# Node stage of a graph layer: normalising one round later, with other places for the squares

### What does this kernel compute?

```python
# row, col = edges; x: (50000, 256)
h = jnp.concatenate([x[row], x[col]], axis=-1)
msgs = jax.nn.silu(h @ W1.T + b1) @ W2.T + b2
agg = jax.ops.segment_sum(msgs, row, num_segments=n_nodes)
agg = agg / (cnt + 1e-08)
gi = agg @ w_ih.T + b_ih
gh = x @ w_hh.T + b_hh
i_r, i_z, i_n = jnp.split(gi, 3, axis=-1)
h_r, h_z, h_n = jnp.split(gh, 3, axis=-1)
r = jax.nn.sigmoid(i_r + h_r)
z = jax.nn.sigmoid(i_z + h_z)
n = jnp.tanh(i_n + r * h_n)
x_new = (1.0 - z) * n + z * x
y = gamma * (x_new - mean(x_new)) / jnp.sqrt(var(x_new) + 1e-05) + beta
out = _layernorm(x + y, axis=-1)          # (v - mean) / sqrt(var + 1e-05)
```

### Which lines change?

ScalarE normalises block t-4 in round t, not t-3. The shifted rows `resid` therefore get four buffers, and VectorE waits for the result of four blocks back before it overwrites one. The store follows the normalising, and a round is added at the end. On ScalarE the squares of the state (first norm) move from behind the first part of the high x to a place ahead of the first gates, and the squares of the result (second norm) from behind the second high x to a place ahead of the second gates. On VectorE the variances move from behind the second low x to a place ahead of the second reset. The first 6 rounds, not 4, stand outside the loop.

```diff
@@ -946,7 +946,7 @@
         cand = sb("cand", [P, 2, ROWS, D], F32)
         new = sb("new", [P, 2, ROWS, D], F32)
         x_beta = sb("x_beta", [P, 2, ROWS, D], F32)
-        resid = sb("resid", [P, 2, ROWS, D], F32)
+        resid = sb("resid", [P, 4, ROWS, D], F32)
         result = sb("result", [P, 2, ROWS, D], F32)
         squares = sb("squares", [P, 2, ROWS, D], F32)
         sum1 = sb("sum1", [P, 2, ROWS], F32)
@@ -1005,7 +1005,7 @@
             return peeled is None or 0 <= peeled - behind < blocks
 
         def steps(engine, step):
-            turns(engine, step, 4, blocks - 4, blocks + 3, UNROLL)
+            turns(engine, step, 6, blocks - 4, blocks + 4, UNROLL)
 
         block = ctx.enter_context(nc.Block())
 
@@ -1030,8 +1030,8 @@
                     load(t.at(1), P)
                 if live(peeled, -2):
                     load(t.at(2), last_parts if peeled == blocks - 3 else P)
-                if live(peeled, 3):
-                    store(t.at(-3), last_parts if peeled == blocks + 2 else P)
+                if live(peeled, 4):
+                    store(t.at(-4), last_parts if peeled == blocks + 3 else P)
 
             steps(sp, step)
             sp.wait_ge(stored[0], 16 * ((blocks + 1) // 2))
@@ -1061,7 +1061,7 @@
                 if live(peeled, 1):
                     difference(t.at(-1))
                     gate_difference(t.at(-1))
-                if peeled is None or peeled >= 2:
+                if peeled is None or 2 <= peeled < blocks + 3:
                     root(t)
 
             steps(pool, step)
@@ -1098,14 +1098,14 @@
 
             def square_result(t):
                 act.wait_ge(less2_set, t.n + 1)
-                squares_of(1, resid[:, t.slot], less2[:, t.slot], spread[:, t.at(3).slot, 1]).then_inc(squared2_set, 1)
+                squares_of(1, resid[:, t.slot4], less2[:, t.slot], spread[:, t.at(3).slot, 1]).then_inc(squared2_set, 1)
 
             def normalise(t):
                 act.wait_ge(shift_set, t.n + 1)
                 if not t.below(2):
                     act.wait_ge(stored[t.slot], 16 * t.use2)
                 for j in range(ROWS):
-                    ins = act.activation(result[:, t.slot, j], resid[:, t.slot, j], ACT.Identity,
+                    ins = act.activation(result[:, t.slot, j], resid[:, t.slot4, j], ACT.Identity,
                                          bias=shift[:, t.slot, j:j + 1], scale=rstd[:, t.at(3).slot, 1, j:j + 1])
                 ins.then_inc(result_set, 1)
 
@@ -1115,23 +1115,24 @@
                     high_x(t, 1)
                 if live(peeled, 1):
                     tanh(t.at(-1))
+                if peeled == 2:
+                    act.wait_ge(spread_clear, 1)
+                if peeled is None or 3 <= peeled < blocks + 3:
+                    act.wait_ge(var_set, t.n - 2)
+                if live(peeled, 2):
+                    square_state(t.at(-2))
                 if live(peeled, 0):
                     gates(t, 0)
                 if live(peeled, -1):
                     high_x(t.at(1), 0)
-                if peeled == 2:
-                    act.wait_ge(spread_clear, 1)
-                if peeled is None or peeled >= 3:
-                    act.wait_ge(var_set, t.n - 2)
-                if live(peeled, 2):
-                    square_state(t.at(-2))
+                if live(peeled, 3):
+                    square_result(t.at(-3))
                 if live(peeled, 0):
                     gates(t, 1)
                 if live(peeled, -1):
                     high_x(t.at(1), 1)
-                if live(peeled, 3):
-                    square_result(t.at(-3))
-                    normalise(t.at(-3))
+                if live(peeled, 4):
+                    normalise(t.at(-4))
 
             steps(act, step)
 
@@ -1228,10 +1229,10 @@
 
             def scale(t):
                 dve.wait_ge(less1_set, t.n + 1)
-                if not t.below(2):
-                    dve.wait_ge(result_set, t.n - 1)
+                if not t.below(4):
+                    dve.wait_ge(result_set, t.n - 3)
                 for j in range(ROWS):
-                    ins = dve.scalar_tensor_tensor(out=resid[:, t.slot, j], in0=new[:, t.slot, j],
+                    ins = dve.scalar_tensor_tensor(out=resid[:, t.slot4, j], in0=new[:, t.slot, j],
                                                    scalar=less1[:, t.slot, j:j + 1], in1=gamma_ps,
                                                    op0=ALU.add, op1=ALU.mult)
                 ins.then_inc(scaled_set, 1)
@@ -1240,7 +1241,7 @@
                 dve.wait_ge(scaled_set, t.n + 1)
                 dve.wait_ge(x_beta_set, t.n + 1)
                 for j in range(ROWS):
-                    ins = dve.scalar_tensor_tensor(out=resid[:, t.slot, j], in0=resid[:, t.slot, j],
+                    ins = dve.scalar_tensor_tensor(out=resid[:, t.slot4, j], in0=resid[:, t.slot4, j],
                                                    scalar=rstd[:, t.slot, 0, j:j + 1], in1=x_beta[:, t.slot, j],
                                                    op0=ALU.mult, op1=ALU.add, accum_out=sum2[:, t.slot, j:j + 1])
                 ins.then_inc(resid_set, 1)
@@ -1274,17 +1275,17 @@
                     add_sums(t, 1)
                 if live(peeled, 1):
                     add_beta(t.at(-1))
+                if peeled is None or 2 <= peeled < blocks + 3:
+                    variances(t, peeled)
                 if live(peeled, 0):
                     reset(t, 1)
                 if live(peeled, -1):
                     low_x(t.at(1), 1)
-                if peeled is None or peeled >= 2:
-                    variances(t, peeled)
                 if live(peeled, 1):
                     update(t.at(-1))
                 if live(peeled, 0):
                     add_mean(t)
-                if peeled is None or peeled >= 2:
+                if peeled is None or 2 <= peeled < blocks + 3:
                     dve.wait_ge(rstd_set, t.n - 1)
                 if live(peeled, 3):
                     turn_shift(t.at(-3))
```

### What did one profiled run look like?

How to read it: one execution, slowest core, us unless ns; L and a number is a source line. 1 busy time by engine, 2 the same in 40 slices (tenths; PEclk the granted TensorE clock), 3 DMA queues, 4 the chain that set the end, 5 groups by cost and what they waited for, 6 DMA issues and landing times.

```text
span 2725.3 us, 48214 instructions
## 1 busy us (share of the span) xinstructions
PE 2222.1 (82%) x13972; PEld 1910.9 (70%) x13972; DVE 2028.8 (74%) x5181; ACT 1414.7 (52%) x3399; POOL 1406.2 (52%) x950
## 2 busy tenths in 40 slices
PE   4567689999999999986487888878887878788873
PEld 2244478999899998976476776667676667666763
DVE  5977755566566656653288888888888888888896
ACT  1144433333333333331157777777777777777776
POOL 1022245777777777775234444444444444444444
PEclk9999989999999999997799888988898989898886
DMA  8999997777777777776645555555555555555552
GB/s 330 393 393 395 395 392 195 139 141 143 137 138 144 141 136 140 143 132 112 125 170 193 193 191 191 192 192 192 192 192 192 192 192 192 192 192 192 192 193 72
DMA packets 144901, 542.93 MB, mean 199 GB/s; under 512 B 16612, under 2 KB 18918, under 8 KB 132366
## 3 DMA queue, kind: packets, MB, share of 16 engines
q1 hardware_dynamic: 97826, 414.04, 40.1%
q0 software_dynamic: 47040, 128.49, 25.3%
HBM read 259.66 MB, written 282.80 MB: 199 GB/s over the span
## 4 chain that ended last, share of the span: by engine, by line
DVE 27%; issue 12%; ACT 10%; PE 1%; DVEq 1%; ACTq 0%; POOL 0%; DMA 0%; POOLq 0%
ACT squares L1091 7%; DVE resid L1243 6%; DVE rz L1204 5%; DVE new L1222 5%; DVE resid L1234 5%; DVE nxt_lo L1194 2%; ACT nxt_hi L1078 2%; DVE cand L1213 1%; DVE cand L1208 1%; DVE var_eps L1254 1%; DVE less L1227 1%; DVE shift L1258 1%; PE nrz_ps L1163 0%; PE h_ps L1164 0%; DVEq L1202 0%
## 5 line engine op out<-in xcount | busy, mean ns | idle before, releaser
L404 POOL DMA_INDIRECT xe<-in_x_dram,gidx x392 | 393.4, 1004 | 168.4 <-issue 144.6
L1050 POOL TENSOR_TENSOR new<-x_in,cand 128x1024 f32<-128x1024 f32 x98 | 232.6, 2373 | 429.4 <-ACT cand L1082 429.4
L416 POOL DMA_INDIRECT sums<-total,sidx x196 | 313.5, 1600 | 152.5 <-DMA sums<-total,sidx 58.1
L1147 PE MATMUL turn_ps<-ident,x_in 128*128 128x128 f32 x784 | 150.4, 324 | 274.7 <-DVE nxt_lo L1194 246.8
L1108 ACT ACTIVATE result<-resid,shift,rstd 128x256 f32<-128x256 f32 x392 | 203.9, 591 | 304.8 <-DVE shift L1258 304.8
L518 ACT ACTIVATE sig<-hid_ps 128x512 f32<-128x512 f32 x98 | 58.6, 598 | 548.3 <-PE hid_ps L680 548.3
L1163 PE MATMUL nrz_ps<-hh_hi,nxt_hi 128*128 128x512 f32 x784 | 332.1, 424 | 0.0
L1163 PE MATMUL nrz_ps<-hh_hi,nxt_lo 128*128 128x512 f32 x784 | 328.4, 419 | 0.0
L1163 PE MATMUL nrz_ps<-hh_lo,nxt_hi 128*128 128x512 f32 x784 | 326.2, 416 | 0.0
L1058 POOL TENSOR_TENSOR rstd<-var_eps,minus_half 128x8 f32<-128x8 f32 x99 | 172.5, 1742 | 291.0 <-DVE var_eps L1254 290.9
L1147 PEld LDWEIGHTS turn_ps<-ident,x_in 128*128 128x128 f32 x784 | 105.5, 164 | 309.3 <-DVE nxt_lo L1194 276.9
(11 more groups left out here) (177 smaller groups left out, 7071.6 us busy)
## 6 DMA issues: line engine op xcount, KB each, us to landing
sums<-fill SPq DMA_DIRECT2D x131, 1152.0 KB, 5.8
g_in<-sums SPq DMA_DIRECT2D x97, 1536.0 KB, 7.5
x_in<-in_x_dram SPq DMA_DIRECT2D x97, 512.0 KB, 3.6
out_dram<-result SPq DMA_DIRECT2D x97, 512.0 KB, 3.0
xe<-in_x_dram,gidx POOLq DMA_INDIRECT x392, 3.7
sums<-total,sidx POOLq DMA_INDIRECT x196, 6.0
g_in<-sums SPq DMA_DIRECT2D x1, 1008.0 KB
xe<-in_L_gnn_w_hh_dram SPq DMA_DIRECT2D x1, 768.0 KB, 5.7
```

The costliest lines, as they stand in the source:

```text
L404: pool.indirect_dma_start(out=xe[:, t.slot4, j, :], out_offset=None, in_=x[:, :], in_offset=bass.IndirectOffsetOnAxis(ap=gidx[:, t.slot4, ...
L416: pool.indirect_dma_start(out=sums[:, :], in_=total[:, t.total_slot, tile, :], in_offset=None, out_offset=bass.IndirectOffsetOnAxis(ap=sid ...
L1050: pool.tensor_tensor(new[:, t.slot], x_in[:, t.slot4], cand[:, t.slot], ALU.subtract).then_inc(diff_set, 1)
L1147: ins = pe.transpose(turn_ps[:, k, jj * P:(jj + 1) * P], x_in[:, t.slot4, 2 * h + jj, k * P:(k + 1) * P], ident[:])
```

### What were the times without the change?

| what | value |
|---|---|
| time, median of 3 runs | 2728.14 us (2724.2 to 2729.04) |
| profiled execution, its own time and its span | 2727.07 us, 2725.3 us |
| granted TensorE clock, mean of the span; of 1600 to 2600 us | 0.921; 0.90 |
| busy from 1600 to 2600 us (all of it node stage) | PE 810.60, DVE 894.89, ACT 732.78, POOL 475.84 us |

### What was predicted before the run?

VectorE was taken to set the node stage's pace. 94 steady rounds x 1.21 us = 114 us less, about 4 us gained in the drain, 4 us given back at the gates: 2614 us from 2728, range 2600 to 2645.

### Did it help?

Slower: a run takes 7.3% more time than it did.

| | time, median | ratio to before, 95% interval |
|---|---|---|
| before, same chip | 2727.55 us | |
| after | 2928.01 us (2922.57 to 2928.6) | 1.0732 (1.0714 to 1.0751) |

The account below looks back on a forecast made before the run.

Parts of the forecast that it names:

- What bounds the stage: Node stage: VectorE sets the pace at 13.70 us a round; its only regular wait, for ScalarE's squares, is 1.21 us.
- That ScalarE's wait for the shift goes and tanh starts earlier: ScalarE, node stage: its 3.09 us wait for the shift goes; tanh starts about 2 us before VectorE's round begins.
- No work is added: Whole change: resid's slots cost no time, and the extra round drains in ScalarE's idle time at the end.
- The gain itself: VectorE's wait ahead of the variances goes because the squares are done earlier: 94 steady rounds x 1.21 us, 114 us less.
- The rival named: TensorE, working 11.1 us a round, would need 13.7 at clock 0.73: 2728 us again; within 0.2% 0.03, slower 0.02.

### Why was the prediction wrong?

The main cause: VectorE and GpSimd collide. With the late normalising, ScalarE's tanh starts as soon as its input is there, about 2 us earlier against VectorE's round than before, and with it GpSimd's two operations on 1024 elements per partition. In the kernel before they started beside VectorE instructions that read one operand from PSUM, the memory of the names ending in `_ps`:

```profile
2002.80 1.04 ACT L1082 ACTIVATE cand<-cand 128x1024 f32<-128x1024 f32 x1
...
2003.76 1.64 DVE L1234 SCALAR_TENSOR_TENSOR resid<-new,less,rows_ps 128x256 f32<-128x256 f32 x4
...
2003.92 2.37 POOL L1050 TENSOR_TENSOR new<-x_in,cand 128x1024 f32<-128x1024 f32 x1 [4.10 <-ACT cand L1082]
...
2005.92 0.68 DVE L1194 TENSOR_TENSOR nxt_lo<-turn_ps,nxt_hi 128x512 fp32r<-128x512 f32 x1
...
2006.37 2.40 POOL L1054 TENSOR_TENSOR new<-new,rz 128x1024 f32<-128x1024 f32 x1
```

Tanh's input, VectorE's sum, is ready here at 2000.71 us, but ScalarE normalises first and reaches tanh at 2002.80. (`rows_ps` is gamma, kept in PSUM.) In the changed kernel GpSimd starts at the last of the four instructions of the residual, which adds `x_beta` to the scaled rows. That instruction, and the small mean of the second norm behind it (`less`), have all their operands in SBUF, the other on-chip memory, and each stands still until the running GpSimd instruction ends: in one round 2.66 us where 0.48 us was usual, and 2.23 us where 0.17 us was. The mean is held in 96 of 98 rounds, the residual in 74. Over the run the two cost 158.3 + 195.5 = 354 us more, against 119 us of removed waiting. With one more wait, which holds GpSimd until that mean is done, both instructions took their own times again and the changed kernel took 2580.39 us against 2716.86 us of the kernel before on the same chip.

Point by point:

- **What bounds the stage.** Right: VectorE's instructions and its one wait for ScalarE's squares, 1.21 us a round. After the change that wait was 2.9 us in the whole run, where it had been 122.3 us.
- **That ScalarE's wait for the shift goes and tanh starts earlier.** Right, and it was counted as pure gain. The prediction did not ask what tanh releases, which is GpSimd's subtraction, nor what VectorE would be doing at that moment.
- **"No work is added", and so 114 us less, 94 rounds without their wait.** This is the step that failed. The sum took VectorE's instructions at their durations of before, though their neighbours in time had moved. Per round it left out about 158.3/98 = 1.6 us at the residual and 195.5/98 = 2.0 us at the mean. VectorE's whole busy time rose by 327.6 us, the 354 us less some 26 us in which its other instructions were shorter or overlapped more. Its waits ahead of the variances fell by 119.4 us, and 11.7 us of idle time fell away in which no wait was recorded, which makes +196.5 us; the span grew by 201.6 us.
- **The gain itself.** Its mechanism was right and its size a little too small: with the collision taken away the kernel ran 136 us under the kernel before, where 114 us were forecast. With the normalising alone moved, and the squares and variances left in place, the wait was still 118.5 us, so their move is needed for the gain. The traces account for the 22 us above the forecast: with the added wait the waits ahead of the variances fell by 118.9 us (122.3 to 3.4), and VectorE's busy time by 18.5 us (2028.8 to 2010.3), though its instructions took the same times one by one: they overlap more.
- **The rival named, that TensorE takes over if its granted clock falls from 0.90 to 0.73.** The granted clock did fall, from 0.90 to 0.84 between 1600 and 2600 us, but VectorE waited for TensorE only 7.4 us in the whole stage. TensorE's waits per round rose from 187.6/73 = 2.6 us to 256.2/64 = 4.0 us, and with GpSimd held back by the added wait the clock was 0.95 from 1600 to 2500 us. The lower clock went with the longer idling and did not set the time.

The trace before had the warning in one of its first rounds, while the pipeline was filling and tanh ran early. VectorE there:

```profile
1397.01 2.73 DVE L1243 SCALAR_TENSOR_TENSOR resid<-resid,rstd,x_beta 128x256 f32<-128x256 f32 x1
...
1399.78 2.18 DVE L1248 TENSOR_SCALAR less<-sum 128x4 f32<-128x4 f32 x1
```

GpSimd beside it:

```profile
1397.04 2.41 POOL L1050 TENSOR_TENSOR new<-x_in,cand 128x1024 f32<-128x1024 f32 x1 [2.01 <-ACT cand L1082]
1399.53 2.40 POOL L1054 TENSOR_TENSOR new<-new,rz 128x1024 f32<-128x1024 f32 x1
```

It is the same pair of instructions, stalled by the same pair of operations, to within 0.1 us of what the changed kernel then did in most rounds. VectorE's two lines put a price on the collision, about 4 us in a round with both stalls, and the new order of the steps let tanh run early in every round.

The Trainium skill, "SBUF — State Buffer", section "Who interferes with whom", states the rule: a VectorE instruction with two SBUF inputs contends with a GpSimd instruction that reads SBUF, as does a `tensor_scalar` in a mode that uses two ports, and the second to issue blocks until the first finishes. The residual (two SBUF inputs, 2.66 us) and the mean (a `tensor_scalar`, 2.23 us) agree with it; that the mean ran in a mode of two ports is not seen in any trace here. The run in which each of GpSimd's two operations was cut into four instructions agrees too: the stalls fell to 0.50 and 0.41 us, and the kernel took 2636.76 us.

### What carries over to other kernels?

When a step is moved earlier, follow what it releases to the next engine, and ask beside which instructions that work will now run: here the VectorE instructions with all operands in SBUF were the ones that must not meet long GpSimd operations. A stall of this kind is no wait in the profile; it shows as one instruction with a longest duration far above its shortest (here 2.72 and 0.47 us for the residual, 2.26 and 0.17 us for the mean, while no other of VectorE's lines in the node stage differed by more than 0.03 us), so compare the two for every line of the busiest engine, in the first rounds too. The median is no guide once most rounds are hit: the mean's was 2.23 us. Either hold GpSimd back with one wait until the exposed instructions are through (2580 us here, against 2717 before the change on that chip), or cut its operations so that a collision costs less (2637 us with each in four pieces).

### What did the runs show of the hardware?

An instruction of four elements per partition can cost 2.2 us when it meets a GpSimd operation of 1024; its size says nothing of the price. A third kind of instruction did the same: the variances, 0.17 us as a rule, once took 0.85 us in the kernel before, from 2702.35 us to 0.04 us behind the end of a GpSimd operation (2700.82 to 2703.16 us).

VectorE instructions with one operand in PSUM ran beside the same operations at their usual times: in the kernel before, 96 of the 196 additions of `nrz_ps` and `g_in` started while one was running, and took 1.21 to 1.22 us, like the others.

Nor does every operation that is recorded on GpSimd hold VectorE up. The small power (`rstd`, 128x8, 1.64 us) runs from 2009.21 to 2010.85 us in the kernel with the added wait; VectorE's update, with two SBUF inputs, starts at 2010.25 us beside it and takes its 0.42 us:

```profile
2010.25 0.42 DVE L1224 SCALAR_TENSOR_TENSOR new<-new,cand 128x256 f32<-128x256 f32 x1
```

In the kernel before, updates run inside such a span as well, and of 392 none took longer than 0.424 us. The power works on 8 elements per partition; in which part of its span it reads them the trace does not show.
